# Pre-norm attention and ternary feed-forward layer: the first stage's x loads on another DMA queue, its statistics in another order

**Profile.** One profiled execution on the slowest core, in us unless ns is written; L12 is line 12 of the kernel. 1 busy time (PEld: TensorE's weight loads), 2 busy tenths in 40 slices (PEclk: granted clock), 3 DMA queues, 4 the chain that ended last, 5 costly groups with the idle time before them and its releaser, 6 DMA issues.

```text
span 2751.3 us, 25546 instructions; the slowest of 8 cores (2731.2 to 2751.3 us)
## 1 busy us (share of the span) xinstructions
PE 1708.9 (62%) x9618; PEld 883.5 (32%) x9618; DVE 946.5 (34%) x1433; ACT 817.1 (30%) x797; POOL 56.2 (2%) x168
## 2 busy tenths in 40 slices
PE   2222232222232187787787787787787785999999
PEld 1222222221220033343343343343343332444444
DVE  2333334541127634434433433434434330111111
ACT  2333334653332223333333333333333331000000
POOL 1000000000001000000000000000000000000000
PEclk8555555555565599999999999999999997999999
DMA  6444456743338600110010010010010016444443
GB/s 142 165 161 153 153 176 231 248 142 111 111 110 271 221 31 29 41 47 31 39 46 31 39 46 31 39 46 31 39 46 31 31 37 228 151 152 152 152 153 124
DMA packets 74602, 290.08 MB, mean 105 GB/s; under 512 B 10864, under 2 KB 12912, under 8 KB 62192
## 3 DMA queue, kind: packets, MB, share of 16 engines
q1 hardware_dynamic: 47024, 194.07, 21.5%
q10 hardware_dynamic: 19584, 76.55, 6.9%
q0 software_dynamic: 7872, 17.83, 2.5%
HBM read 212.93 MB, written 76.55 MB: 105 GB/s over the span
## 4 chain that ended last, share of the span: by engine, by line
PE 54%; DMA 15%; DVE 10%; ACT 8%; issue 7%; DVEq 2%; SPq 1%; POOL 1%; ACTq 0%; POOLq 0%
PE pb L793 17%; PE pb L800 17%; PE pb L939 16%; DMA wdqh<-wdq_st 4%; DMA nqt_sb<-wut 3%; DVE h_sb L812 3%; DMA nqt_sb<-wgt 3%; ACT kres L810 3%; DMA nqt_sb<-wdt 2%; ACT nqh_sb L284 1%; DVE st_cols L817 1%; ACT wdq_st L420 1%; PE pb L504 1%; PE pb L479 1%; DVEq L409 1%
## 5 line engine op out<-in xcount | busy, mean ns | idle before, releaser
L793 PE MATMUL pb<-wgq,qres 128*128 128x512 bf16 x2048 | 807.7, 394 | 286.6 <-DVE qres L776 252.1
L800 PE MATMUL pb<-wuq,qres 128*128 128x512 bf16 x2048 | 806.3, 394 | 0.0
L939 PE MATMUL pb<-wdq_sb,nqt_in 128*128 128x512 bf16 x2048 | 444.4, 380 | 19.2 <-DMA nqt_in<-nqh 19.2
L812 DVE SCALAR_TENSOR_TENSOR h_sb<-pb,st_cols,kres 128x1024 f32<-128x1024 f32 x128 | 164.3, 1284 | 735.9 <-ACT kres L810 735.9
L793 PEld LDWEIGHTS pb<-wgq,qres 128*128 128x128 bf16 x2048 | 206.9, 101 | 551.1 <-issue 332.3
L810 ACT ACTIVATE kres<-pb,st_cols 128x1024 f32<-128x1024 f32 x128 | 142.5, 1114 | 495.7 <-PE pb L800 334.8
L800 PEld LDWEIGHTS pb<-wuq,qres 128*128 128x128 bf16 x2048 | 205.7, 100 | 253.5 <-issue 33.9
L939 PEld LDWEIGHTS pb<-wdq_sb,nqt_in 128*128 128x128 bf16 x2048 | 200.8, 98 | 262.5 <-issue 22.4
L297 PE MATMUL pb<-ident_sb,nqh_sb 128*128 128x128 bf16 x256 | 32.4, 306 | 282.5 <-ACT nqh_sb L284 282.5
L504 PE MATMUL pb<-qres,kres 128*128 128x128 bf16 x528 | 53.4, 263 | 234.3 <-ACT pt L522 220.0
L870 ACT ACTIVATE nqh_sb<-h_sb,konst 128x4096 bf16<-128x4096 f32 x32 | 118.7, 3708 | 215.4 <-DVE h_sb L868 215.4
(11 more groups left out here) (153 smaller groups left out, 1401.9 us busy)
## 6 DMA issues: line engine op xcount, KB each, us to landing
nqh<-nqt_sb ACTq DMA_DIRECT2D x32, 1024.0 KB, 3.9
nqt_in<-nqh SPq DMA_DIRECT2D x32, 1024.0 KB, 7.2
x_st<-x1h SPq DMA_DIRECT2D x32, 512.0 KB, 3.2
x_in<-x1h SPq DMA_DIRECT2D x32, 512.0 KB, 8.1
y<-out_sb ACTq DMA_DIRECT2D x32, 512.0 KB, 8.3
x_st<-x SPq DMA_DIRECT2D x22, 512.0 KB, 4.1
nqh_sb<-wdt SPq DMA_DIRECT2D x19, 512.0 KB, 4.4
nqt_sb<-wdt SPq DMA_DIRECT2D x19, 512.0 KB, 5.4
```

Of the source, the lines that this page charges most:

```text
L793: tt = sc.op('t', (lambda c=c, o0=o0, gb=gb, half=half, par=par: (lambda e: e.matmul(gb[:, half * 512:(half + 1) * 512], xqTb[par][:, c * ...
L800: tt = sc.op('t', (lambda c=c, o0=o0, ub=ub, half=half, par=par: (lambda e: e.matmul(ub[:, half * 512:(half + 1) * 512], xqTb[par][:, c * ...
L812: v_stt_q[(i, qtr)] = sc.op('v', (lambda qtr=qtr, ub=ub, i=i: (lambda e: e.scalar_tensor_tensor(h_sb[:, qtr * 1024:(qtr + 1) * 1024], ub, ...
L939: tt = sc.op('t', (lambda c=c, half=half, par=par: (lambda e: e.matmul(dps[par][:, half * 512:(half + 1) * 512], nqt_in[par][:, c * 128:(c ...
```

**Timings so far.**

| | before |
|---|---|
| time, median of 3 runs | 2751.85 us (2750.17 to 2752.69) |
| the profiled execution's own time | 2752.88 us |
| its span, slowest core | 2751.3 us (cores 2731.2 to 2751.3) |
| TensorE busy | 1708.9 us, 62% |
| VectorE busy | 946.5 us, 34% |
| ScalarE busy | 817.1 us, 30% |
| GpSimd busy | 56.2 us, 2% |
| DMA, mean over the span | 105 GB/s |

**Reference program.**

```python
def reference(x, Wq, Wk, Wv, Wo, w_gate, w_up, w_down):   # x: (8, 4096, 1024) f32
    x = x + attn(layernorm(x))     # causal, one head of 128, softmax(Q K^T / sqrt(128)) V @ Wo
    x = x + ffn(layernorm(x))
    return x

def _weight_quant(w):              # ternary, scaled by the mean of |w| over the whole matrix
    scale = 1.0 / clip(mean(abs(w)), 1e-05)
    return clip(round(w * scale), -1.0, 1.0) / scale
def _act_quant(x):                 # 8 bits, scaled by each row's maximum
    scale = 127.0 / clip(max(abs(x), axis=-1, keepdims=True), 1e-05)
    return clip(round(x * scale), -128.0, 127.0) / scale
def _bitlinear(x, w):
    return einsum('bsi,oi->bso', _act_quant(x), _weight_quant(w))
def ffn(x):                        # 1024 -> 4096 -> 1024
    return _bitlinear(silu(_bitlinear(x, w_gate)) * _bitlinear(x, w_up), w_down)
```

**Modification.** The load of a tile of x in the first stage goes from SyncE's queue to GpSimd's (with other semaphores of the same kind). In the loop over tiles, the normalisation of tile i is emitted first, then the mean and variance of tile i+1, then the row sums of tile i+2; before, this order was the reverse. `emit_p1_B2(i)` ends with the x load of tile i+3.

```diff
@@ emit_xload_p1
-        v = sc.op('q', (lambda i=i, par=par: (lambda e: e.dma_start(
-            out=x3[par], in_=x_d[i * 128:(i + 1) * 128, :])))(), waits=w, inc='DPX%d' % par, n=16)
-        dg_x[i] = ('DPX%d' % par, v)
+        v = sc.op('g', (lambda i=i, par=par: (lambda e: e.dma_start(
+            out=x3[par], in_=x_d[i * 128:(i + 1) * 128, :])))(), waits=w, inc='DGX%d' % par, n=16)
+        dg_x[i] = ('DGX%d' % par, v)
@@ the loop over tiles
     for i in range(NT):
+        s_ln1x = emit_p1_B2(i)
+        if i + 1 < NT:
+            emit_p1_B1(i + 1)
         if i + 2 < NT:
             emit_p1_A(i + 2)
-        if i + 1 < NT:
-            emit_p1_B1(i + 1)
-        s_ln1x = emit_p1_B2(i)
         emit_p1_geo(i, s_ln1x)
```

**Effect.** Faster: a run takes 1.8% less time than it did.

The changed kernel takes 2702.04 us (median of 8 runs, 2695.96 to 2704.11) against 2750.75 us before (8 runs, 2747.97 to 2752.69). The ratio is 0.9821, 95% interval 0.981 to 0.9832: 48.7 us or 1.8% less, where 2.2% were forecast. The time lies 11 us above the forecast of 2691 us and inside its range.

The account below looks back on a forecast made before the run. The prediction took the first stage to be bound by a loop of latencies, with weight loads held behind the x load in SyncE's queue. 2751.85 - 67 (tiles) + 6 (later start) gave about 2691 us, range 2668 to 2720 us.

Parts of the forecast that it names:

- What bounded the first stage: First stage: a loop of latencies, not an engine; x load waits for a normalisation, three weight loads behind it on SyncE's queue.
- The gain per tile: First stage: 9.9 + 1.2 = 11.1 us a tile instead of 13.4, 2.3 us less for 29 tiles, 67 us.
- The start: Start of first stage: x loads queue behind four attention weights on GpSimd's queue, first tile 6 us later.
- The later stages are unchanged: Stages after the first: no change in time, so only the first stage's -67 and +6 us count.
- The strongest way to a slower time: GpSimd's queue: x loads take 15 us beside weight pieces, about 14 us a tile, near 2770 us; slower had chance 0.04.

**Why the prediction was right, and where it was off.**

**What bounded the first stage: right.** The prediction said that the load of a later tile of x, which waits for a normalisation, held three weight loads behind it in SyncE's queue, so that each tile ended in a wait for a landing. This wait was the main cause of the old time, and taking it away is the gain. With the x loads moved to GpSimd's queue and the statistics left in the old order, the kernel took 2698.61 us, 53.7 us less than before on the same chip (2752.26 us), and ScalarE's waits for weight pieces in a stretch of 260 us were down to at most 0.2 us, from 46.6 us before (0.3 us in the changed kernel). With the new order alone, x still on SyncE's queue, it took 2714.71 us, and the chain still went from normalisation to x load to a landing of 8.17 us.

**The gain per tile: right.** It was taken from the last two tiles of before, which had no x load to gate, as 9.9 us and 1.2 us for the statistics of a later tile, 11.1 us together. Measured: 11.02 us, against 13.40 us; over 29 tiles 69 us, where 67 us were forecast. The last two tiles of the changed kernel, which carry no later tile's statistics, take 9.7 us each ((367.61 - 348.25) / 2), so these cost 1.3 us. The row sum stands ahead of VectorE's copy in the new order, and the copy starts 4.01 us after the normalisation instead of 2.50 us. In the old order the same tile carries the square on ScalarE instead and takes 10.77 us: beside the queue change the new order brings nothing.

**The start: mis-sized.** The prediction took 6 us for x queued behind the attention weights on GpSimd; the first normalisation moved by 10.8 us, from 17.94 to 28.76 us. On the mean of the cores the time from the first to the last normalisation fell by 66.8 us, the 67 us of the forecast, and with the late start 55.9 us were left of it at the end of the first stage, where 61 us were forecast. Taking the late start away did not bring its 11 us back: with the first three x loads put back on SyncE's queue the first normalisation came at 16.15 us and the kernel took 2698.67 us, which is not told apart from 2702.04 us. The projections of the first tile then waited for the attention weights, the first stage ended 7.4 us earlier, and the second and third stages took 4.5 us of that back.

**"The later stages are unchanged": this step failed.** The work in them is unchanged, their time isn't: 4.6 us were lost in the second stage and 3.1 us between the up and the down matmuls, together the 7.7 us by which the gain of the first stage (55.9 us, mean of the cores) shrank to 48.2 us. In the second stage the loss comes with the loads of the weight pieces that are quantised there: when 28 of its 32 gate and up pieces were loaded to a half, the stage took 377.7 us in the kernel before and 378.7 us in the changed one, a loss of 1.0 us instead of 4.6 us.

Why these loads go slower is argued and not shown, but the cores' own times point one way. Before, the cores that reached the stage ahead of their neighbour (0, 3, 5 and 7, by 5.4 to 8.4 us) took 380.1 us for it on average, the others 388.6 us; in the changed kernel neighbours are at most 2.4 us apart, and the mean is 389.0 us. With the halved loads in the kernel before, the lead was as long and worth nothing (377.6 and 377.8 us). Bursts that ran near 400 GB/s at first now run near 300, and with the new order alone, which left the eight cores 13.8 us apart, the stage took 385.9 us. No run set the cores apart by itself. "The two NeuronCores of a domain share its bandwidth", says the Trainium skill, HBM Reference, section Specifications (TRN2), with about 425 GB/s for a core alone and 358 GB/s when both stream. The bursts near 400 and near 300 GB/s fit that in kind; no run here had one core alone.

The 3.1 us before the down matmuls lie in the landing of the 8 MB of quantised weights that are read back there: 29.9 us before and 33.4 us after, mean of the cores, and longest on cores 2 and 3 (35.1 and 37.2 us), which reach that load within 0.6 us of each other; before, neighbours reached it 13.9 us or more apart. No run changed this load, so its cause stays open.

**The strongest way to a slower time didn't come.** It said that x loads on GpSimd's queue would land in 15 us beside the weight pieces; in the changed kernel the 32 of them land in 7.1 us (median; 20.6 us at most, at the start), and the square that reads one starts 10.3 us after its issue (207.24 to 217.57 us).

**What to carry to other kernels.**

A DMA that waits on a semaphore holds every DMA behind it in its issuing engine's queue; here a weight load whose buffer was free at 207.42 us went out at 212.20 us. Put a load that waits for late work on another queue than loads that could go at once, and look in the trace for independent transfers that are issued in one burst behind a single wait. The tail of a loop, where the gating load runs out, already shows what a tile costs without it (9.9 us here, and 9.7 us in the tail of the changed kernel). A gain in an early stage of an 8-core program need not reach the end whole (55.9 us became 48.2 us): compare the ends of every stage on every core, and how far apart the cores are, before later stages are called unchanged.

**What the runs showed of the hardware.**

Moving a load to another queue paid far more than the time to issue it. A 512 KB x load takes 0.33 us of SyncE's queue and 0.58 us on GpSimd; the tile became 2.4 us shorter, since what was saved was the wait at the head of the queue. The Trainium skill, DMA: Bandwidth & Descriptors, section Issuing engines are not separate DMA queues, says that issuing from several engines at once will only save the sequencer's time to initiate the DMA, usually small. That covers the issue itself. In these runs an issue waited on a semaphore, and there moving it saved 53.7 us of the kernel's time with nothing else changed.

The attention weights (512 KB each in memory as f32, 256 KB on the chip as bf16) took 10.3 to 18.4 us to land in the changed kernel, and the first x load, issued behind them at 4.89 us, landed after 19.14 us; the median of the 32 x loads, 512 KB each, was 7.1 us.

The same load-heavy stage ran faster on a core that led its neighbour: 380.1 us with a lead of 5.4 to 8.4 us, 388.6 us for the core behind, and 389.0 us on average with neighbours at most 2.4 us apart. What sets this is argued above and not shown.
